# A fused attention and mixture-of-experts kernel: the row lists of the experts in two parts, the counts on the tensor engine, the routing steps in another order

### What does this kernel compute?

```python
logits = x @ router_weight                       # 1024 tokens, 16 experts
top_vals, top_idx = top_k(softmax(logits), 4)    # each token goes to 4 experts
gate, up = split(x @ gate_up_proj[e]); routed += aff * (silu(gate) * up) @ down_proj[e]
shared = (silu(x @ shared_gate_w) * (x @ shared_up_w)) @ shared_down_w
t = t + routed + shared
```

### What was edited?

The list matrix is made in two parts: the columns of the first round (51 of them, `near`) and the rest (144, `far`). The near marks are made first, and `sum_near` stands ahead of unit 0's down projection; the far marks and `sum_far` come behind it. GpSimd starts its first gather on the near lists alone. The sum of counts over the eight token tiles, eight dependent additions on VectorE, becomes accumulating matmuls; `mask`, `upper` and `ones` become 16-bit. The steps for the number of rounds come later, with a semaphore of their own that each reader of `rounds` waits for, and TensorE also waits for the far lists ahead of its loop. The orders on VectorE and ScalarE around unit 0 are changed.

```diff
@@ -29,6 +29,8 @@
 SLOTS = MAX_ROUNDS * ROUND_SLOTS
 UNIT_COLS = -(-CAP // P)
 SLOT_COLS = (MAX_ROUNDS * EXPERTS + 1) * UNIT_COLS
+NEAR_COLS = (EXPERTS + 1) * UNIT_COLS
+FAR_COLS = SLOT_COLS - NEAR_COLS
 NARROW = 2 * P
 W1, W3 = 1408, 1408 // P
 ROUND = 12582912.0
@@ -171,8 +173,11 @@
         at += FH * HALF // 2
         h_lo = early[:, at:at + FH * HALF // 2].bitcast(F16).rearrange("p (m n) -> p m n", m=FH)
         at += FH * HALF // 2
-        at_col = early[:, at:at + NT * TOPK * SLOT_COLS // 2].bitcast(F16).rearrange("p (i c) -> p i c", c=SLOT_COLS)
-        at += NT * TOPK * SLOT_COLS // 2
+        near = NEAR_COLS + NEAR_COLS % 2
+        at_near = early[:, at:at + NT * TOPK * near // 2].bitcast(F16).rearrange("p (i c) -> p i c", c=near)
+        at += NT * TOPK * near // 2
+        at_far = early[:, at:at + NT * TOPK * FAR_COLS // 2].bitcast(F16).rearrange("p (i c) -> p i c", c=FAR_COLS)
+        at += NT * TOPK * FAR_COLS // 2
 
 
         def per_choice(first, n):
@@ -186,8 +191,9 @@
         picked = per_choice(Z_RING * C + TOPK * one, TOPK)
         wraps = per_choice(Z_RING * C + 2 * TOPK * one, MAX_ROUNDS)
         first = (Z_RING + UNIT_COLS) * C
-        logits, elog, mask, before = [per_expert(first + i * one) for i in range(4)]
-        totals, slot_e = [per_expert(at + i * one) for i in range(2)]
+        logits, elog = [per_expert(first + i * one) for i in range(2)]
+        mask = early[:, first + 2 * one:first + 2 * one + one // 2].bitcast(F16).rearrange("p (t e) -> p t e", e=EXPERTS)
+        slot_e = per_expert(at)
 
         b12 = sb("b12", [D, 2])
         alpha = sb("alpha", [P, 1])
@@ -210,14 +216,14 @@
         resum = sb("resum", [P, NT])
         etop = sb("etop", [P, NT, TOPK])
         expert_ids = sb("expert_ids", [P, EXPERTS])
-        run = sb("run", [P, NT + 1, EXPERTS])
+        load = sb("load", [P, EXPERTS])
         base = sb("base", [P, EXPERTS])
         slot_f = sb("slot_f", [P, NT, TOPK])
         most = sb("most", [P, 1])
         most2 = sb("most2", [P, 4])
         room = sb("room", [P, MAX_ROUNDS, EXPERTS])
-        upper = sb("upper", [P, P])
-        ones = sb("ones", [P, P])
+        upper = sb("upper", [P, P], F16)
+        ones = sb("ones", [P, P], F16)
         abs_part = sb("abs_part", [P, 3, ABS_PARTS])
         abs_sum = sb("abs_sum", [P, 3])
         abs_all = sb("abs_all", [P, 3])
@@ -242,7 +248,7 @@
         pt = bank("pt")
         pg = bank("pg")
         gate_ps, up_ps, y_ps = pa, pb, [ps, pt, pg, pe_]
-        list_ps = gate_ps[0][:, 0:SLOT_COLS]
+        near_ps, far_ps = gate_ps[0][:, 0:NEAR_COLS], gate_ps[1][:, 0:FAR_COLS]
         third_ps = y_ps[2][:, 0:KC * THIRD].rearrange("p (k n) -> p k n", k=KC)
 
         x_in = [sem(f"x_in{n}") for n in range(BATCH)]
@@ -292,6 +298,7 @@
         turned_in = sem("turned_in")
         listed = sem("listed")
         placed = sem("placed")
+        rounds_ready = sem("rounds_ready")
         list_summed = sem("list_summed")
         ids_ready = sem("ids_ready")
         rows_in = [sem(f"rows_in{j}") for j in range(UNIT_COLS)]
@@ -334,6 +341,8 @@
             return piece.rearrange("p (k c) -> p k c", k=DOWN_K)
 
         def rounds_of(eng):
+            eng.wait_ge(rounds_ready, 2)
+            eng.nop(nofuse=True)
             return eng.value_load(rounds[0:1, 0:1], min_val=1, max_val=MAX_ROUNDS)
 
         def chunk_of(c):
@@ -481,6 +490,7 @@
                 pool.wait_ge(tokens_out[j], 16 * (NT // Z_RING))
             pool.wait_ge(listed, 1)
             gather_rows(lists)
+            pool.wait_ge(listed, 2)
             n = rounds_of(pool)
             with pool.Fori(0, n * EXPERTS) as u:
                 gather_next(u)
@@ scalar engine: the copies and roundings around the first unit are reordered (cut)
             hidden_high(0, 0, HALF)
+            z_high(2)
             silu(0, 1, HALF)
+            z_high(3)
+            hi(0, 2, 1)
             zn_copy(6)
             zn_copy(7)
             hidden_high(0, 1, HALF)
+            z_high(4)
+            z_high(5)
+            make_ternary(3)
+            hi(0, 3, 0)
             silu(0, 2, HALF)
...
@@ -844,9 +854,17 @@
 
             def count():
                 pe.wait_ge(mask_ready, 1)
-                T.matmul(ps[:, 0:P], upper[:, :], mask[:, :, :].rearrange("p t e -> p (t e)"), start=True, stop=True)
-                T.matmul(ps[:, P:2 * P], ones[:, :], mask[:, :, :].rearrange("p t e -> p (t e)"),
-                         start=True, stop=True).then_inc(counted, 1)
+                ahead = ps[:, 0:P].rearrange("p (t e) -> p t e", e=EXPERTS)
+                T.matmul(ps[:, 0:P], upper[:, :], mask[:, :, :].rearrange("p t e -> p (t e)"), start=True, stop=False,
+                         skip_group_check=True)
+                for t in range(NT - 1):
+                    later = NT - 1 - t
+                    T.matmul(ahead[:, t + 1:NT, :], ones[:, :], mask[:, t:t + 1, :].to_broadcast([P, later, EXPERTS]),
+                             start=False, stop=(later == 1), skip_group_check=True)
+                for t in range(NT):
+                    mm = T.matmul(ps[:, P:P + EXPERTS], ones[:, :], mask[:, t, :], start=(t == 0), stop=(t == NT - 1),
+                                  skip_group_check=True)
+                mm.then_inc(counted, 1)
 
             def three(out, hi_a, lo_a, hi_b, lo_b, first, last, **flags):
                 T.matmul(out, hi_a, hi_b, start=first, stop=False, **flags)
@@ -862,12 +880,21 @@
                                m == 0 and o == 0, m == FH - 1, skip_group_check=True)
                 return mm
 
-            def sum_lists():
+            def sum_near():
 
                 pe.wait_ge(hid_ready, FH + 1)
                 pe.wait_ge(placed, MARKS)
                 for i in range(NT * TOPK):
-                    mm = T.matmul(list_ps, at_row[:, i, :], at_col[:, i, :], start=(i == 0), stop=(i == NT * TOPK - 1))
+                    mm = T.matmul(near_ps, at_row[:, i, :], at_near[:, i, 0:NEAR_COLS], start=(i == 0),
+                                  stop=(i == NT * TOPK - 1))
+                mm.then_inc(list_summed, 1)
+
+            def sum_far():
+
+                pe.wait_ge(hid_ready, FH + 2)
+                pe.wait_ge(placed, MARKS + 1)
+                for i in range(NT * TOPK):
+                    mm = T.matmul(far_ps, at_row[:, i, :], at_far[:, i, :], start=(i == 0), stop=(i == NT * TOPK - 1))
                 mm.then_inc(list_summed, 1)
 
             def gate_up(U, m, g, n):
@@ -982,16 +1009,18 @@
             gate_up(0, 2, 1, HALF)
             gate_up(0, 3, 0, HALF)
             gate_up(0, 3, 1, HALF)
+            count()
             gate_up(0, 4, 0, HALF)
-            count()
             gate_up(0, 4, 1, HALF)
             for m in range(5, FH):
                 gate_up(0, m, 0, HALF)
                 gate_up(0, m, 1, HALF)
+            sum_near()
             down(0, SHARED, 0, first_unit=True)
-            sum_lists()
             down(0, SHARED, 1, first_unit=True)
-
+            sum_far()
+
+            pe.wait_ge(listed, 2)
             n = rounds_of(pe)
             with pe.Fori(0, n * EXPERTS) as u:
                 few = pe.value_load(narrow[0:1, bass.ds(u, 1)], min_val=0, max_val=1)
@@ -1133,7 +1162,6 @@
                 link(V.tensor_tensor(mask[:, :, :], onehot[:, 0, :, :], onehot[:, 1, :, :], ALU.add))
                 link(V.tensor_tensor(mask[:, :, :], mask[:, :, :], onehot[:, 2, :, :], ALU.add))
                 V.tensor_tensor(mask[:, :, :], mask[:, :, :], onehot[:, 3, :, :], ALU.add).then_inc(mask_ready, 1)
-                step(V.memset(run[:, 0, :], 0.0))
 
             def affinities():
                 dve.wait_ge(elog_ready, 2)
@@ -1144,17 +1172,13 @@
 
             def number():
                 dve.wait_ge(counted, 1)
-                link(V.tensor_copy(totals[:, :, :], ps[:, P:2 * P].rearrange("p (t e) -> p t e", e=EXPERTS)))
-                for t in range(NT):
-                    link(V.tensor_tensor(run[:, t + 1, :], run[:, t, :], totals[:, t, :], ALU.add))
-                link(V.tensor_tensor(before[:, :, :], ps[:, 0:P].rearrange("p (t e) -> p t e", e=EXPERTS),
-                                     run[:, 0:NT, :], ALU.add))
-
-                step(V.tensor_tensor(slot_e[:, :, :], before[:, :, :],
+                before = ps[:, 0:P].rearrange("p (t e) -> p t e", e=EXPERTS)
+                step(V.tensor_tensor(slot_e[:, :, :], before,
                                      base[:, :].rearrange("p (o e) -> p o e", o=1).to_broadcast([P, NT, EXPERTS]), ALU.add))
                 for r in range(1, MAX_ROUNDS):
-                    step(V.tensor_scalar(wraps[:, r, :, :], before[:, :, :], float(r * CAP), float(ROUND_SLOTS - CAP),
+                    step(V.tensor_scalar(wraps[:, r, :, :], before, float(r * CAP), float(ROUND_SLOTS - CAP),
                                          ALU.is_ge, ALU.mult))
+                step(V.tensor_copy(load[:, :], ps[:, P:P + EXPERTS]))
```

(110 more changed lines are left out.)

### What did one profiled run look like?

The page is one execution under the profiler, slowest core; times in us unless marked ns, Lnnn a source line. Parts: engine busy times, 40 slices in busy tenths (PEclk is TensorE's granted clock), DMA queues, the critical chain, the costliest instruction groups (busy, mean ns, idle before and its releaser), DMA issues. The chain is left out here.

```text
span 990.2 us, 20477 instructions
## 1 busy us (share of the span) xinstructions
PE 924.9 (93%) x7568; PEld 609.5 (62%) x7569; DVE 636.5 (64%) x1299; ACT 543.1 (55%) x857; POOL 149.4 (15%) x174
## 2 busy tenths in 40 slices
PE   5998996999999999999999999999999969984897
PEld 4545543667866766866777767777774438762453
DVE  5388786547755545655556755655674985667776
ACT  3685776456754545654556655655663303233775
POOL 0000101101220220120211120121114731002000
PEclk9999998999999999999999999999999998997999
DMA  8870656777877566686568767866877620000001
GB/s 279 272 259 1 244 168 162 238 222 235 272 249 219 183 216 217 233 247 220 197 214 272 242 232 222 258 227 216 271 231 265 184 82 3 4 3 1 1 22 65
DMA packets 165566, 181.93 MB, mean 184 GB/s; under 512 B 54769, under 2 KB 133105, under 8 KB 165522
## 3 DMA queue, kind: packets, MB, share of 16 engines
q1 hardware_dynamic: 152882, 147.35, 46.7%
q0 software_dynamic: 9936, 32.12, 9.9%
q10 hardware_dynamic: 2704, 1.87, 0.6%
HBM read 155.09 MB, written 14.68 MB: 171 GB/s over the span
## 5 line engine op out<-in xcount | busy, mean ns | idle before, releaser
L1094 DVE SCALAR_TENSOR_TENSOR w_lo<-raw_first,w_hi 128x1024 f16<-128x1024 f32 x144 | 172.7, 1219 | 52.6 <-ACT w_hi L585 52.6
L852 PE MATMUL pa<-x,w_hi 128*128 128x256 f16 (+2 forms) x576 | 171.2, 297 | 3.7 <-DMA x<-early 2.6
L853 PE MATMUL pa<-x,w_hi 128*128 128x256 f16 (+2 forms) x576 | 171.3, 297 | 0.0
L854 PE MATMUL pa<-x,w_lo 128*128 128x256 f16 (+2 forms) x576 | 171.2, 297 | 0.0
L852 PE MATMUL pb<-x,w_hi 128*128 128x256 f16 (+2 forms) x576 | 170.6, 296 | 0.0
L853 PE MATMUL pb<-x,w_hi 128*128 128x256 f16 (+2 forms) x576 | 170.6, 296 | 0.0
L854 PE MATMUL pb<-x,w_lo 128*128 128x256 f16 (+2 forms) x576 | 170.6, 296 | 0.0
L1101 DVE SCALAR_TENSOR_TENSOR between<-pb,between 128x320 f32<-128x320 f32 (+1 forms) x144 | 74.0, 514 | 131.9 <-ACT between L589 131.9
L585 ACT ACTIVATE w_hi<-raw_first 128x1024 f16<-128x1024 f32 x144 | 147.8, 1050 | 14.3 <-PE pt L854 12.9
L1094 DVE SCALAR_TENSOR_TENSOR w_lo<-raw_last,w_hi 128x1024 f16<-128x1024 f32 x72 | 87.7, 1218 | 59.3 <-ACT w_hi L585 59.3
L593 ACT CAST early<-between 128x320 f16<-128x320 f32 (+1 forms) x144 | 68.4, 475 | 95.0 <-DVE between L1101 95.0
(11 more groups left out here) (292 smaller groups left out, 1606.3 us busy)
## 6 DMA issues: line engine op xcount, KB each, us to landing
raw_first<-in_gate_up SPq DMA_DIRECT2D x96, 512.0 KB, 4.9
raw_last<-in_gate_up SPq DMA_DIRECT2D x32, 512.0 KB, 4.0
raw_first<-in_down SPq DMA_DIRECT2D x32, 512.0 KB, 5.4
raw_last<-in_down SPq DMA_DIRECT2D x32, 512.0 KB, 3.6
chunks<-in_f SPq DMA_DIRECT2D x16, 704.0 KB, 5.6
slot_y<-chunks POOLq DMA_DIRECT2D x16, 512.0 KB, 3.3
chunks<-in_f SPq DMA_DIRECT2D x6, 768.0 KB, 4.6
raw_first<-in_sgate SPq DMA_DIRECT2D x6, 512.0 KB, 6.0
```

What stands on the lines that cost most here:

```text
L852: T.matmul(out, hi_a, hi_b, start=first, stop=False, **flags)
L853: T.matmul(out, hi_a, lo_b, start=False, stop=False, **flags)
L854: return T.matmul(out, lo_a, hi_b, start=False, stop=last, **flags)
L1094: V.scalar_tensor_tensor(w_lo[:, j % RING, c], raw[j % RING][:, c], W_SCALE, w_hi[:, j % RING, c], ALU.mult, ALU.subtract).then_inc(split_ ...
```

### What were the times without the change?

| | us |
|---|---|
| median of 3 runs | 994.48 |
| the runs | 999.56, 994.48, 990.11 |
| span of the profiled execution | 990.2 |
| PE busy over the span | 924.9 (93%) |
| DVE busy over the span | 636.5 (64%) |
| ACT busy over the span | 543.1 (55%) |

### What happened to the run time?

Change in run time: +0.58%.

| | kernel before | changed kernel |
|---|---|---|
| median of 19 runs each, us | 992.48 | 999.30 |
| lowest to highest, us | 989.75 to 999.56 | 992.84 to 1004.06 |
| the profiled execution: its time, its span, us | (not listed), 990.2 | 998.59, 996.6 |
| changed to before, ratio and 95% interval | | 1.0058 [1.004, 1.0076] |

The changed kernel is slower by 0.58%, about 5.8 us. The medians alone lie 6.8 us apart, and the spans of the two profiled executions 6.4 us.

The account below looks back on a forecast made before the run. TensorE was taken to bound the kernel: 6.1 and 2.6 us removed, about 1.5 us for list passes, 1 us for counts and 1 us for the far-lists wait added, some 5 us saved. Forecast 990 us, between 983 and 996.

Parts of the forecast that it names:

- the 6.1 us for the last mark and 2.6 us for the turned rows: TensorE's waits, in unit 0 for the last marks and ahead of unit 1 for the turned rows: 6.1 and 2.6 us removed.
- The extra wait before reading the number of rounds: Ahead of the loop, TensorE waits for the far lists, copied after the last pass: about 1 us added.
- A mark costs 0.27 us a choice with the narrow columns: VectorE's near marks, 51 instead of 195 columns: 0.27 us a choice against about 0.4 before, 8.7 us in all.
- Zero to 5 us of VectorE's work shows as a wait: VectorE must end the near marks by about 140 us instead of 156; 0 to 5 us expected to show as a wait.
- the 15 forecast: The near lists, for which GpSimd stood 24.0 us, should come some 15 us earlier, so the 2.6 us go.
- Two short list passes cost 1.5 us more than the one slow pass: List matmuls on TensorE: a full-clock pass takes 2.5 to 3.5 us; two cost about 1.5 us more than one slow pass.
- The counts: On TensorE, sixteen short matmuls in place of two: about 1 us more.
- The rival for a slower end: Near marks about 8 us late: `sum_near` stalls TensorE ahead of the whole down projection, 998 us; no separate chance given.

### Why was the prediction wrong?

The prediction was 990 us (983 to 996), a saving of 5 us from the 994.48 us of the three runs then known; over 19 runs each the kernel went from 992.48 to 999.30 us, 0.58% slower (0.40 to 0.76%).

The main cause is the entry of the expert loop. TensorE's sequencer used to load the number of rounds and start the branch into unit 1 while the last 17 to 19 matmuls of unit 0 were still running, a lead of 4.0 us. The change puts the far lists' short matmuls last and a wait for their copy behind them, so that loads and branch begin when TensorE has stopped, and the branch itself takes 7.0 us in place of 4.1: 9.88 us idle in place of 2.63, about the whole of the 7.1 us lost between the first matmul of unit 0 and the first of unit 1. One wait of that kind in the otherwise unchanged kernel before cost 0.66% (0.38 to 0.94%), as much as the whole change. With the far lists moved between the halves of the down projection the idle time was 5.9 us and the loss 0.29% (0.13 to 0.45%). It is a net cause: the change also won 6.1 us, the wait for the marks, and lost them again to 6.6 us of new waits behind VectorE's marks. With half of the near marks left out these waits fell to 1.6 us and the kernel was level with the one before (1.0004), its entry still 10.9 us long. So either of the two, the entry or the new waits, is about the size of the whole loss.

Step by step:

- *TensorE bounds the kernel, and the 6.1 us for the last mark and 2.6 us for the turned rows are what can be won.* The first did go. The second was not to be won by earlier rows: in the kernel before the rows landed at 173.6 us and the branch ended at 173.4, and in the kernels where the rows had long landed the first matmul still came 0.46 us after the branch's end, so that earlier rows alone were worth 0.1 us. With half of the marks left out, when the near lists and the gather came earlier still, the entry stayed at 10.9 us. A profile names a transfer as releaser where a branch of the sequencer, which counts as neither busy nor wait, ended at nearly the same time.
- *The extra wait before reading the number of rounds costs about 1 us.* This is the step that failed most. With the turned rows' 2.6 us gone and this 1 us added, TensorE should have stood about 1 us ahead of unit 1; it stood 9.88. The copy itself was 0.3 us, and the load began 0.7 us after the last matmul. The price is the lead that the wait takes away, and what stood behind it was put at nothing: two register loads (1.7 us with what goes with them) and a branch of 7.0 us, of which 4.0 us used to lie under matmuls. The branch is longer than the 4.1 us of before because its instruction transfer now starts among unit 1's weight loads: with these held back it took 3.4 us. The Trainium skill, "Runtime: NRT & Kernel Launch", section "Instruction fetch mechanics", says that a taken branch to a place outside the fetched window must wait for a transfer of instructions; the traces agree, with one 16 KB instruction transfer inside each of the branches into unit 1, and branches of 0.08 to 0.26 us once the loop runs.
- *A mark costs 0.27 us a choice with the narrow columns, 8.7 us in all.* Mis-sized: 0.365 us, 11.7 us in all. VectorE's timeline of the changed kernel:

```profile
131.66 0.30 DVE L1224 TENSOR_SCALAR early<-place,at_f,token_ids 128x51 f16<-128x51 f16 x1
131.86 0.25 DVE L1223 TENSOR_SCALAR early<-place,at_f 128x128 f16<-128x128 f16 x1
132.03 0.30 DVE L1224 TENSOR_SCALAR early<-place,at_f,token_ids 128x51 f16<-128x51 f16 x1
...
151.77 0.20 DVE L1364 CAST lists<-pa 128x51 uint32<-128x51 f32 x1
```

  and of the kernel before:

```profile
143.23 0.33 DVE L1200 TENSOR_SCALAR early<-place,at_f,token_ids 128x195 f16<-128x195 f16 x1
143.47 0.25 DVE L1199 TENSOR_SCALAR early<-place,at_f 128x128 f16<-128x128 f16 x1
```

  From one start to the next, a row mark holds VectorE 0.16 us, before and after the change. A column mark of 195 elements held it 0.24 us, one of 51 holds it 0.20: a quarter of the columns, five sixths of the time. Splitting the lists thus made the marks ahead of the near lists barely cheaper, and added the far ones.
- *Zero to 5 us of VectorE's work shows as a wait.* 6.6 us did, more than the 6.1 us that the change removed. The marks stood ahead of the gating products that TensorE was waiting for; putting the products first turned the waits into 5.9 us for the marks. The near lists came at 151.8 us in place of 161.0, 9 us earlier and not the 15 forecast, and the turned rows landed only 2.4 us earlier (171.2 in place of 173.6): the first of their three transfers took 9.1 us from issue to landing in place of 3.9.
- *Two short list passes cost 1.5 us more than the one slow pass.* Wrong in sign: 1.00 and 2.16 us in place of 4.58. Each pass had been priced at 2.5 to 3.5 us from matmuls of 195 columns, but the two have 51 and 144. The counts cost 0.3 us more, forecast as about 1.
- *The rival for a slower end: near marks about 8 us late, 998 us.* The near pass began at 147.4 us, 7 us after the 140 us at which it was wanted, and the time is near that of the rival. But that is luck: the late marks made TensorE wait 6.6 us, which only cancels the 6.1 us won, and the sum of the rival did not hold the entry, which is the rest. A result within 1% either way had a chance of 0.80, and it was one.

What stays open: what the change would be worth with the entry cured. Holding back the weight loads brought the branch to 3.4 to 4.1 us and the entry's idle time, with the far lists moved, to 2.5 us, but the weights then came late, more of unit 1 ran at half clock, and it took 3 to 7 us more. A form with neither cost was not tried. Nor is it shown how the 2.9 us that the moved far lists gained in the kernel's time divide over its parts: its one profile shows 0.7 us of them up to unit 2.

### What carries over to other kernels?

Ahead of a register load, a loop or a branch on TensorE, leave long matmuls last and no wait: the sequencer's lead is some number of instructions, and what hides a far branch is that number times the length of the last matmuls. When a consumer is to be served earlier, ask first whether the engine that prepares for it is free in that earlier place, and price narrow VectorE steps from a row of about their own width, not by the share of columns. An idle stretch that the profile gives to a transfer just ahead of a loop should be checked against the sequencer's own lines. And idle time taken from ahead of a unit is not won whole where the granted clock is low behind it: with 2.5 us less idle time, 2.2 us more of unit 1's work ran at half clock and the unit took 1.1 us longer.

### What did the runs show of the hardware?

- The branch into the loop's far half took 4.1 us before the change and 6.2 to 7.7 us in the kernels whose branch fell among unit 1's weight loads, but 3.4 and 4.1 us in the two kernels with those loads held: the instruction transfer started 1.0 and 1.7 us after the branch in these two, 1.6 us after it in the kernel before and 4.6 us after it in the changed kernel. In all of them the branch ended 2.3 to 2.5 us after the transfer had started.
- The sequencer's lead over TensorE was 4.0 us behind matmuls of 0.216 us and 1.2 us behind matmuls of 0.068 us, 17 to 19 matmuls in both, 34 to 38 instructions with their weight loads. The Trainium skill, "TensorE: Matmul & The Clock Gate", section "Architectural detail: the array is 16× 32×32, not 1× 128×128", states a queue depth of 64 for TensorE; the lead seen here is smaller, and the measured one decides; no run shows what sets it.
- Thirty-two list matmuls took 4.58 us at a granted clock of mostly 0.5 with 195 columns, 2.16 us at full clock with 144 and 1.00 us with 51; the 144-column pass took 3.62 us where most of it fell on the lower level.
- At the entry of unit 1 the granted clock was 0.50 after the idle time and came back to 1.00 at 186.0 us with the unit begun at 182.7, at 186.8 with it begun at 181.3, and at 186.2 with it begun at 180.2. A 320-column matmul came every 0.27 us at 0.50 and every 0.14 us at 1.00.
